# The gate-up product of a feed-forward step kept in its PSUM bank instead of an SBUF tile

## The edit

The second product of gate and up goes back into the up bank that it reads, and L729 and L1171 read it there. T3 stays for the 8 steps whose low half GpSimd forms and, in the last tile of passes 2 and 3, no up bank is read, but one is written. TensorE may overwrite an up bank once the low half of the step that had it is done, not once the product is. The wait of VectorE for the low half before the second product stays in passes 2 and 3 alone.

```diff
--- before.py
+++ after.py
@@ -443,6 +443,11 @@
         def up_bank(f, a):
             return UP + a
 
+        def hidden_tile(f, hf, j, a):
+
+            r = rows(f, j)
+            return T3[r, :] if low_on_pool(f, hf, j) else PS[r, up_bank(f, a), :]
+
         def value_bank(hf, i):
 
             return 2 * hf + i if i < 2 else 4 + i
@@ -726,7 +731,7 @@
                 act.wait_ge(up_mul, st + 1)
 
                 after(act, down_done, st if isinstance(j, int) and j == 0 else st - 1)
-                sc.activation(HH[r, a, 0, :], T3[r, :], ACT.Copy).then_inc(hid_hi, 1)
+                sc.activation(HH[r, a, 0, :], hidden_tile(f, hf, j, a), ACT.Copy).then_inc(hid_hi, 1)
 
             def glu_side(f, hf, j):
                 t = HOSTED[f, hf]
@@ -1156,10 +1161,12 @@
                                        ALU.mult).then_inc(gated, 1)
                 dve.wait_ge(up_done, st + 1)
                 dve.wait_ge(gated, st + 1)
-                after(dve, hid_lo, st)
+                if f >= 2:
+                    after(dve, hid_lo, st)
                 scale = 0.5 * SH / (SX * SW) ** 2
                 up = T1[r, 1, :] if last_tile(f, j) else PS[:, up_bank(f, a), :]
-                v.scalar_tensor_tensor(T3[r, :], T2[r, 0, :], scale, up, ALU.mult,
+                hidden = hidden_tile(f, hf, j, a)
+                v.scalar_tensor_tensor(hidden, T2[r, 0, :], scale, up, ALU.mult,
                                        ALU.mult).then_inc(up_mul, 1)
                 for x in splits(f, hf, j):
                     split(*x)
@@ -1168,7 +1175,7 @@
                     turn_variance(n, UPH * th + 1)
                 if not low_on_pool(f, hf, j):
                     dve.wait_ge(hid_hi, st + 1)
-                    v.tensor_tensor(HH[r, a, 1, :], T3[r, :], HH[r, a, 0, :], ALU.subtract).then_inc(hid_lo, 1)
+                    v.tensor_tensor(HH[r, a, 1, :], hidden, HH[r, a, 0, :], ALU.subtract).then_inc(hid_lo, 1)
 
             def glu_side(f, hf, j):
                 t = HOSTED[f, hf]
@@ -1591,7 +1598,7 @@
                         tail[0]()
                     if not last_tile(f, j):
 
-                        after(pe, up_mul, st if start else st - 1)
+                        after(pe, hid_lo, st - 1)
                         for k in range(KD):
                             ins = product(PS[:, up_bank(f, a), :], lambda s: w[:, j, s, D + k * P:D + (k + 1) * P],
                                           lambda s: XT[:, s, k, tok], k == 0, k == KD - 1)
```

## The computation

```python
def _L0_ffn_ref(h_shard, w_gate_up, w_down):
    gate_up = jnp.einsum('bsh,oh->bso', h_shard, w_gate_up)
    gate, up = jnp.split(gate_up, 2, axis=-1)
    h = jax.nn.silu(gate) * up                 # 1024 hidden features
    return jnp.einsum('bsi,hi->bsh', h, w_down)
...
x = x + 0.5 * _L0_ffn_ref(_layernorm(x), L0_ffn_w_gate_up, L0_ffn_w_down)
x = x + _L0_attn_ref(_layernorm(x), ...)
x = x + 0.5 * _L0_ffn_ref(_layernorm(x), L0_ffn_w_gate_up, L0_ffn_w_down)
x = x + 0.5 * _L1_ffn_ref(_layernorm(x), ...)  # 8 experts of 176, a shared one of 704: silu(g) * u
x = x + _L1_attn_ref(_layernorm(x), ...)
x = x + 0.5 * _L1_ffn_ref(_layernorm(x), ...)
```

## The kernel as it stood

| What | Value |
|---|---|
| time, median of 3 | 836.0 us |
| span of the profiled execution | 835.5 us |
| TensorE busy (matmul) | 718.3 us, 86% |
| VectorE busy | 628.1 us, 75% |
| ScalarE busy | 458.0 us, 55% |
| GpSimd busy | 402.9 us, 48% |
| TensorE, 17 to 60 us and 60 to 108 us | busy 39.49 of 43 and 40.24 of 48 us |
| VectorE, the same two stretches | busy 38.11 of 43 and 43.46 of 48 us |
| GpSimd, the same two stretches | busy 20.31 of 43 and 31.70 of 48 us |
| TensorE waits for L1171, whole span | 20.5 us in 17 waits |
| L1162 (second product), full tiles | 52 of 689 ns |

### One profiled run, no edit

One profiled execution on the slowest core, in us unless ns is written; L12 is line 12 of the kernel. 1 busy time (PEld: TensorE's weight loads), 2 busy tenths in 40 slices (PEclk: granted clock), 3 DMA queues, 4 the chain that ended last, 5 costly groups with the idle time before them and its releaser, 6 DMA issues. The chain is left out here.

```text
span 835.5 us, 17560 instructions
## 1 busy us (share of the span) xinstructions
PE 718.3 (86%) x5515; PEld 483.5 (58%) x5515; DVE 628.1 (75%) x1436; ACT 458.0 (55%) x1033; POOL 402.9 (48%) x412
## 2 busy tenths in 40 slices
PE   7898959999979999989898699855897598988985
PEld 3454437777636777755455466433785487545652
DVE  5989878778787778698987577543898596775646
ACT  3444568887757788646423266325574475324541
POOL 4545766767666676358636277424005320331440
PEclk8999989999989999999999799976799598998997
DMA  9999994000000000030001243300000010013324
GB/s 371 328 303 182 241 216 2 0 0 0 1 1 1 0 0 0 1 120 1 1 14 51 77 116 109 133 1 1 1 2 1 18 35 2 2 61 88 115 84 151
DMA packets 64945, 59.07 MB, mean 71 GB/s; under 512 B 29106, under 2 KB 59186, under 8 KB 64370
## 3 DMA queue, kind: packets, MB, share of 16 engines
q1 hardware_dynamic: 60706, 47.85, 23.5%
q0 software_dynamic: 3744, 10.26, 3.5%
q10 hardware_dynamic: 432, 0.15, 0.1%
HBM read 27.92 MB, written 30.33 MB: 70 GB/s over the span
## 5 line engine op out<-in xcount | busy, mean ns | idle before, releaser
L1504 PE MATMUL PS<-XT,WA 128*128 128x512 f16 x432 | 101.2, 382 | 0.0
L611 POOL TENSOR_TENSOR ARENA<-ARENA,ST 128x512 f32<-128x512 f32 x64 | 66.6, 1040 | 65.5 <-DVE ST L1284 65.5
L729 ACT ACTIVATE ARENA<-T 128x512 f16<-128x512 f32 (+1 forms) x56 | 35.2, 628 | 109.2 <-DVE T L1162 101.7
L1504 PE MATMUL PS<-WA,ARENA 128*128 128x256 f16 (+2 forms) x960 | 68.4, 213 | 12.7 <-DVE ARENA L1171 11.7
L1504 PEld LDWEIGHTS PS<-WA,ARENA 128*128 128x128 f16 x960 | 56.6, 97 | 29.0 <-DVE ARENA L1171 17.6
L570 POOL DMA_INDIRECT yt_rows<-WA,DIX x46 | 45.4, 987 | 55.0 <-ACT WA L861 41.0
L1504 PEld LDWEIGHTS PS<-XT,WA 128*128 128x128 f16 (+1 forms) x432 | 42.6, 99 | 44.9 <-issue 2.1
L1264 DVE TENSOR_REDUCE ST<-PS 128x2 f32<-128x512 f32 x64 | 44.0, 687 | 27.7 <-PE PS L1504 26.7
L1504 PE MATMUL PS<-KVR,ARENA 128*128 (+1 forms) x384 | 58.2, 280 | 7.5 <-DVE ARENA L1256 4.6
L1504 PE MATMUL PS<-XT,WC 128*128 128x512 f16 x264 | 62.3, 387 | 2.4 <-DVE T L1155 1.4
L762 ACT ACTIVATE ARENA<-PS,ST 128x256 f32<-128x256 f32 x128 | 59.3, 470 | 7.0 <-DVE ST L1267 6.8
(11 more groups left out here) (184 smaller groups left out, 1799.5 us busy)
## 6 DMA issues: line engine op xcount, KB each, us to landing
xs_rows<-ROUT SPq DMA_DIRECT2D x2, 9252.0 KB, 45.9
WA<-xs_rows SPq DMA_DIRECT2D x46, 129.0 KB
WB<-wb_dram SPq DMA_DIRECT2D x1, 4096.0 KB, 21.6
WC<-wc_dram SPq DMA_DIRECT2D x1, 2304.0 KB, 27.3
WA<-wa_dram SPq DMA_DIRECT2D x4, 512.0 KB, 7.3
WA<-wa_dram SPq DMA_DIRECT2D x1, 2048.0 KB, 12.9
WA<-yt_rows SPq DMA_DIRECT2D x4, 512.0 KB, 4.1
WB<-yt_rows SPq DMA_DIRECT2D x4, 512.0 KB, 6.0
```

The source lines that it names most:

```text
L611: pl.tensor_tensor(pr, pr, rs.broadcast_to([P, 2, S]), ALU.mult).then_inc(norm_done, 1)
L729: sc.activation(HH[r, a, 0, :], T3[r, :], ACT.Copy).then_inc(hid_hi, 1)
L1504: ins = te.matmul(dst, left(a), right(b), start=first and n == 0, stop=last and n == 2, skip_group_check=True)
```

## On the chip

The kernel now needs 0.96% less time.

The changed kernel takes 827.8 us (median of 5 runs, 822.3 to 829.8) against 836.0 us: a ratio of 0.9904, with a 95% interval of 0.9875 to 0.9932, so 8.2 us faster (5.7 to 10.5).

A forecast was written before the change was run, and what follows sets the result against it. TensorE and VectorE were taken as both close to full in the first pass. About 4 us there plus 0.5 from later passes gave 836.0 - 4.5 = 831.5 us, between 828 and 835.2, with 0.76 for faster.

The forecast's parts named there:

- most of the 6.1 us: First pass: TensorE waits 7 times, 6.1 us in all, for the low half; about 4 us of it would come back.
- the term for the later passes: Second pass has few long low halves, the later two none; together they would give about 0.5 us.
- The price feared for the other side: Product's PSUM write 150 ns longer, GpSimd holding up weight splits: 48 steps lose 0.12 us each, 841 us; slower 0.08.
- The new wait of TensorE for the low half: Before the up product: should cost nothing, as TensorE has waited for that same count for the previous step's down product.
- The wait of VectorE that went away: VectorE's wait for the low half before the second product: had been met already; no gain was counted for it.

## Review

### Why the side was right and the size too small

Pass 0 and pass 1 are the two runs of the first layer's dense block, 16 steps each; the low half of a step is VectorE's subtraction (L1171 before, L1178 after) that TensorE's down product waits for; GpSimd splits weights for later stages beside it.

**The main cause.** VectorE's low-half subtraction had two operands in SBUF and was held up while GpSimd's weight splits ran; with one operand in PSUM it no longer is. Its mean over 44 full tiles fell from 915 to 684 ns. Shown from both sides: in the changed kernel low halves that start 0.18 us after a GpSimd subtraction take 0.68 us where they took 1.64, and in the kernel before, with GpSimd's splits left out of the steps of pass 0, all 16 low halves of the pass take 0.66 to 0.69 us from SBUF. The Trainium skill, page "SBUF — State Buffer", section "Who interferes with whom", says that a VectorE instruction with two SBUF inputs contends with a GpSimd instruction that reads SBUF, that one with at most one SBUF input (outside its two-port modes) doesn't, and that issue order decides who blocks; the 1.64 us of a low half from SBUF behind GpSimd, the 0.68 us of one from PSUM in the same place, and the 0.68 us of one from SBUF ahead of GpSimd, whose own subtraction then takes 1.52 us instead of 1.16, agree with all three.

**The forecast reasoned so about pass 0, and rightly:** "most of the 6.1 us" that TensorE waits there for low halves would come back, "say 4". Those waits fell from 6.1 to 1.6 us, and over three traces of each kind the pass is 4.6 us shorter (88.47 to 83.89).

**The step that failed is the term for the later passes,** "about 0.5" us for passes 1 to 3 on the ground that the second has few long low halves. Pass 1 alone gave 2.4 us (72.39 to 70.00, three traces of each kind, agreeing within 0.2 us). The count of long low halves was the wrong measure. Only 4 of 16 were held in the pass, 1.6 us too long together, and one of these lies ahead of the cut, so that 1.1 us of the excess are left inside the 72.4. The hold-up also worked the other way: low halves from SBUF slowed GpSimd's splits (in one step 1.39 us beside a low half from SBUF, 0.79 beside one from PSUM), which the sum put at nothing. With the operand in PSUM GpSimd's busy time in the pass fell from 41.98 to 38.30 us for the same work. ScalarE's weight splits wait for GpSimd, and the high half that the low half needs stands behind them on ScalarE; its delay behind the product fell from 4.9 to 3.3 us over the pass, and TensorE's waits for the low half from 5.6 to 3.3. These 5.6 us, nearly the 6.1 of pass 0, could be read in the trace before, and the forecast counted only the latter. Without GpSimd's splits in pass 1, one run of each kernel, the PSUM bank still shortens the pass by 0.8 us (65.81 to 64.98), so about two thirds of the 2.4 need GpSimd; how much of this is the held low half and how much the held split was not tried apart. ScalarE's copy (628 to 593 ns) and the product (689 to 696) explain about 16 x 28 ns = 0.45 us of the 0.8; the rest was not pinned down.

**The sum by the traces is 4.6 + 2.4 = 7.0 us,** which makes 829.0 us and lies inside the range of the forecast. The kernel with the change in pass 0 alone was 4.1 us faster at the medians and that with it in passes 1 to 3 alone 2.9, which is 7.0 too; by their ratios it is 3.6 (1.1 to 6.1) and 1.6 (-0.6 to 3.8), so that the agreement to the tenth is luck. The 8.2 us measured have an interval of 5.7 to 10.5, so nothing further has to be explained, and the last 1.2 us were not assigned to anything. Passes 2 and 3, where no low half of VectorE was held up (683 to 693 ns before), gave next to nothing, as forecast: from the first to the last low half of each of their halves the two traces differ by less than 0.1 us (15.46 and 15.48, 11.87 and 11.95, 19.55 and 19.47, 7.10 and 7.04).

**The price feared for the other side was not there.** The product into PSUM takes 7 ns longer, not 150. (48 steps of 0.12 us would have made 841.8 us, not 841.) GpSimd does hold up VectorE's weight splits as well, and in pass 1 the eight of 88x256 went from a mean of 805 to 866 ns, but the change did not make that worse by enough to matter: VectorE's busy time in pass 1 fell from 64.4 to 63.4 us, and that from 17 us to the end of pass 0 fell from 67.8 to 58.7 us, by 9.0, somewhat more than the 8.4 us of the held low halves.

**The waits.** The new wait of TensorE for the low half before it reuses an up bank shows no cost, as forecast: with this wait everywhere but the tile of pass 1 still in SBUF, pass 1 took 72.32 us against 72.36. The wait of VectorE that went away gave nothing in pass 1: with it put back, and the bank in PSUM, the pass took 69.94 us against 70.04. In pass 0 it was not tried by itself.

**Where the trace misleads.** The two profiled spans differ by 15.0 us, nearly twice the medians. Near the end lies a stretch of 45.41 us in the one, at a granted clock of 0.89 of TensorE's 2.4 GHz, and of 42.62 us in the other, at 0.96; the kernel with the SBUF tile and without GpSimd's splits in pass 0 also ran it at 0.96 and took 42.94 us.

### What to carry to other kernels

Where VectorE and GpSimd work side by side, look at the minimum, median and maximum of each VectorE instruction with two SBUF operands: the same shape at 0.68 and at 1.64 us is a sign of being held up, which a median of 0.69 us hides. The sum of the excess is not the price, though: 8.4 us of it in pass 0 gave 4.6 us and 1.1 to 1.6 us of it in pass 1 gave 2.4. Nearer came the fall of TensorE's waits for that operation, 4.5 and 2.3 us. Look on GpSimd's side too, since its operations are held up by VectorE's (1.52 us for 1.16), and at what waits for them. A value that came from PSUM and is read once or twice more can stay there, where the second operand's place decides; here it cost 7 ns in the write and gave 231 ns a subtraction, at the price of holding its bank longer. Size such a gain by the stage in which VectorE or TensorE has no slack, and compare stages over several traces, since a stretch of 42.6 us took 45.4 where the granted clock was 0.89 and not 0.96.

### What the runs showed of the hardware that was not expected

VectorE's norm, a tensor-scalar operation with one f32 tensor in SBUF (L1048), is held up by GpSimd in the same way: in pass 0 of the kernel before the fourth of a set takes 1.31 us where the quick ones take 0.40, and it stays so in the changed kernel. Its instructions from 0 to 110 us, before, after, and in the kernel with the SBUF tile and GpSimd quiet in pass 0 (ns min/median/max; the maximum of each lies in the set behind the steps of pass 0):

```profile
L1048 DVE TENSOR_SCALAR XN<-X,MV,RSTD x16: 402/1116/1490, 7.5 to 106.1; 128x256 f32<-128x256 f32 x16
```

```profile
L1053 DVE TENSOR_SCALAR XN<-X,MV,RSTD x16: 405/1153/1486, 7.4 to 100.5; 128x256 f32<-128x256 f32 x16
```

```profile
L1050 DVE TENSOR_SCALAR XN<-X,MV,RSTD x16: 404/410/1486, 7.3 to 96.2; 128x256 f32<-128x256 f32 x16
```

With GpSimd quiet the median is 0.41 us. This is a part of the 4 us by which that kernel's pass 0 is shorter still than the changed kernel's, 79.7 against 83.9 us. The same section of the Trainium skill's "SBUF — State Buffer" counts tensor_scalar among the operations that can enter a two-port mode and so contend. That it is held up agrees with these rows; in which mode it ran no row shows.
